# Another table of slots for the side work between the expert jobs of a two-layer hybrid block

## The edit

Only the tables that say in which slot a piece of side work is done are changed, with the order of the PSUM bank's uses that follows from them, and the rule of the fetches. No instruction is added or taken away, and no size changes. By slot (second half m = 1, third half m = 2; pairs are the two batches):

| side work | second half before | after | third half before | after |
|---|---|---|---|---|
| add x | 3, 4 | same | 1, 2 | 0, 1 |
| stats x | 4, 5 | same | 2, 3 | 0, 2 |
| turn x | 6, 7 | 6, 8 | 4, 5 | 3, 5 |
| project, taps | 7, 9 | same | 5, 7 | 4, 6 |
| conv i, gate | 8, 11 | same | 6, 9 | 5, 8 |
| silu | 9, 12 | 8, 11 | 7, 10 | 6, 9 |
| recur | 9, 12 | same | 7, 10 | 6, 9 |
| finish | 11, 13 | 11, 14 | 9, 11 | 9, 10 |
| means | 11, 13 | same | 9, 11 | 8, 10 |
| rms (GpSimd) | 9, 11 | same | 7, 9 | 6, 8 |
| out | 13, 14 | same | 11, 12 | 9, 12 |
| stats y | 13, 15 | same | 11, 13 | 10, 12 |
| root y (GpSimd) | 11, 13 | 11, 12 | 9, 11 | 8, 9 |
| turn y | 15, 17 | same | 13, 15 | 12, 14 |
| logits, softmax, exp | 18 | same | 16 | 15 |
| top, first | 19 | 18 | 17 | 15 |
| second, weigh | 20 | 19 | 18 | 16 |
| ranks, slots | 21 | same | 19 | 17 |
| scale | 20, 21 | same | 19, 20 | 17, 19 |
| spread | 22 | same | 20 | 18 |
| lanes | 22, 23 | same | 20, 21 | 18, 19 |
| number, ids, experts | 23 | same | 21 | 19 |

In the first half logits moves from slot 7 to 8, and nothing else. In the last half the two adds move from slots 4, 5 to 5, 6. Jobs are fetched after the return of the job 8 before (9 before it), and the first ones of the second half from return 15 on (17 before), those of the last half from return 64 on (66 before). The first two hunks of the diff only break lines differently and are left out.

```diff
@@ -1220,36 +1220,41 @@
         TAIL = [81, 82, 85, 87]
         IN_HEADS = {'sums0': 31, 'moments0': 32, 'apply0': (34, 39), 'turn0': 44, 'sums1': 48, 'moments1': 49, 'apply1': (50, 51),
                     'turn1': 54, 'logits': 59, 'softmax': 60, 'exp': 60, 'top': 61, 'first': 62, 'second': 63, 'ranks': 64, 'weigh': 64,
-                    'scale0': 65, 'scale1': 66,
-                    'slots': 65, 'spread': 66, 'spread2': 67, 'high': 67, 'lanes0': 68, 'lanes1': 69, 'number': 70,
-                    'ids': 71, 'experts': 72, 'sums2': 73, 'moments2': 74, 'apply2': (77, 78), 'turn2': 80}
+                    'scale0': 65, 'scale1': 66, 'slots': 65, 'spread': 66, 'spread2': 67, 'high': 67, 'lanes0': 68, 'lanes1': 69,
+                    'number': 70, 'ids': 71, 'experts': 72, 'sums2': 73, 'moments2': 74, 'apply2': (77, 78), 'turn2': 80}
         FIRST_FETCH = 58
         ROOTS_IN_HEADS = {26: 0, 39: 1, 59: 2}
-        IN_FIRST = {'stats': 4, 'apply': 5, 'turn': 6, 'logits': 7, 'softmax': 8, 'exp': 8, 'top': 9, 'first': 10, 'second': 11,
-                    'ranks': 12, 'weigh': 12, 'scale': (12, 13), 'slots': 13, 'spread': 14, 'lanes': (15, 16), 'number': 17,
-                    'ids': 17, 'experts': 18, 'taps': 19}
-
-
-        def later(first, scale):
-            at = {'add x': (0, 1), 'stats x': (1, 2), 'apply x': (2, 3), 'turn x': (3, 4), 'project': (4, 6), 'taps': (4, 6),
-                  'conv f': (4, 7), 'tanh': (5, 8), 'conv i': (5, 8), 'gate': (5, 8), 'silu': (6, 9), 'recur': (6, 9),
-                  'squares': (7, 10), 'finish': (8, 10), 'means': (8, 10), 'out': (10, 11),
-                  'stats y': (10, 12), 'apply y': (11, 13), 'turn y': (12, 14),
-                  'logits': 15, 'softmax': 15, 'exp': 15, 'top': 16, 'first': 16, 'second': 17, 'ranks': 18, 'weigh': 17,
-                  'scale': scale, 'slots': 18, 'spread': 19, 'lanes': (19, 20), 'number': 20, 'ids': 20, 'experts': 20,
-                  'root x': (-2, -1), 'rms': (6, 8), 'root y': (8, 10)}
-            return {k: tuple(n + first for n in slots) if type(slots) is tuple else slots + first for k, slots in at.items()}
-
-        IN_LATER = {1: later(3, (17, 18)), 2: later(1, (18, 19))}
-        LAST_SLOT = {0: JOBS, 1: 24, 2: JOBS, 3: JOBS}
-        ADDS_IN_LAST = (4, 5)
-
-
-        X_USES = [("turn", 1, 0), ("turn", 1, 1), ("logits", 0), ("ranks", 0), ("number", 0), ("turn", 1, 2), ("turn", 1, 3),
-                  ("logits", 1), ("ranks", 1), ("number", 1)]
-        for m in (1, 2):
-            X_USES += [("turn", 2, 2 * m - 2), ("turn", 2, 2 * m - 1), ("gate", 2 * m - 2), ("gate", 2 * m - 1), ("means", 2 * m - 2), ("means", 2 * m - 1),
-                       ("turn", 3, 2 * m - 2), ("turn", 3, 2 * m - 1), ("logits", m + 1), ("ranks", m + 1), ("number", m + 1)]
+        IN_FIRST = {'stats': 4, 'apply': 5, 'turn': 6, 'logits': 8, 'softmax': 8, 'exp': 8, 'top': 9, 'first': 10, 'second': 11,
+                    'ranks': 12, 'weigh': 12, 'scale': (12, 13), 'slots': 13, 'spread': 14, 'lanes': (15, 16), 'number': 17, 'ids': 17,
+                    'experts': 18, 'taps': 19, 'root': 2}
+
+        IN_SECOND = {'add x': (3, 4), 'stats x': (4, 5), 'apply x': (5, 6), 'turn x': (6, 8), 'project': (7, 9), 'taps': (7, 9),
+                     'conv f': (7, 10), 'tanh': (8, 11), 'conv i': (8, 11), 'gate': (8, 11), 'silu': (8, 11), 'recur': (9, 12),
+                     'squares': (10, 13), 'finish': (11, 14), 'means': (11, 13), 'out': (13, 14), 'stats y': (13, 15), 'apply y': (14, 16),
+                     'turn y': (15, 17), 'logits': 18, 'softmax': 18, 'exp': 18, 'top': 18, 'first': 18, 'second': 19, 'ranks': 21,
+                     'weigh': 19, 'scale': (20, 21), 'slots': 21, 'spread': 22, 'lanes': (22, 23), 'number': 23, 'ids': 23, 'experts': 23,
+                     'root x': (1, 2), 'rms': (9, 11), 'root y': (11, 12)}
+        IN_THIRD = {'add x': (0, 1), 'stats x': (0, 2), 'apply x': (2, 3), 'turn x': (3, 5), 'project': (4, 6), 'taps': (4, 6),
+                    'conv f': (4, 7), 'tanh': (5, 8), 'conv i': (5, 8), 'gate': (5, 8), 'silu': (6, 9), 'recur': (6, 9),
+                    'squares': (7, 10), 'finish': (9, 10), 'means': (8, 10), 'out': (9, 12), 'stats y': (10, 12), 'apply y': (11, 13),
+                    'turn y': (12, 14), 'logits': 15, 'softmax': 15, 'exp': 15, 'top': 15, 'first': 15, 'second': 16, 'ranks': 17,
+                    'weigh': 16, 'scale': (17, 19), 'slots': 17, 'spread': 18, 'lanes': (18, 19), 'number': 19, 'ids': 19, 'experts': 19,
+                    'root x': (-1, 0), 'rms': (6, 8), 'root y': (8, 9)}
+        IN_LATER = {1: IN_SECOND, 2: IN_THIRD}
+        LAST_SLOT = {0: 23, 1: 24, 2: 23, 3: 23}
+        ADDS_IN_LAST = (5, 6)
+
+
+        X_USES = [("turn", 1, 0), ("turn", 1, 1), ("logits", 0), ("ranks", 0), ("number", 0), ("turn", 1, 2)]
+        for s in range(JOBS):
+            X_USES += [use for key, use in (("turn", ("turn", 1, 3)), ("logits", ("logits", 1)), ("ranks", ("ranks", 1)), ("number", ("number", 1)))
+                       if IN_FIRST[key] == s]
+        for m, table in IN_LATER.items():
+            for s in range(JOBS + 3):
+                X_USES += [("turn", 2, 2 * m - 2 + k) for k in range(2) if table["turn x"][k] == s]
+                X_USES += [use for k in range(2) for key, use in (("project", ("gate", 2 * m - 2 + k)), ("finish", ("means", 2 * m - 2 + k)),
+                                                                 ("turn y", ("turn", 3, 2 * m - 2 + k))) if table[key][k] == s]
+                X_USES += [(key, m + 1) for key in ("logits", "ranks", "number") if table[key] == s]
 
         def bank_x_tensor(*which):
 
@@ -1905,7 +1910,7 @@
 
         def between_pool(m, s):
 
-            if m == 0 and s == 2:
+            if m == 0 and s == IN_FIRST["root"]:
                 norm_root(1, 3)
             if m in (1, 2):
                 at = IN_LATER[m]
@@ -1924,7 +1929,7 @@
 
 
             m, s = divmod(J, JOBS)
-            return (J - ROWS, max(17 + s // 2, J - 9), max(2 * JOBS - 1, J - 9), max(3 * JOBS - 3 + s // 2, J - 9))[m]
+            return (J - ROWS, max(15 + s // 2, J - 8), max(45, J - 8), max(64 + s // 2, J - 9))[m]
 
         def jobs_pool():
```

More of the change, by code:

```diff
@@ L852, in build @@
         PARTS_VECTOR = {4: 3, 5: 4, 8: 7, 9: 8}
-        FRONT = {'totals': 1, 'parts': 2, 'rows': {3: 1, 4: 2, 5: 3}, 'differences': 6, 'clear': {1: 5, 3: 6},
-                 'bounds': {5: 2, 6: 3}, 'most': 7, 'scale': 8}
+        FRONT = {'totals': 1, 'parts': 2, 'rows': {3: 1, 4: 2, 5: 3}, 'differences': 6, 'clear': {1: 5, 3: 6}, 'bounds': {5: 2, 6: 3},
+                 'most': 7, 'scale': 8}
         T_STARTS = 10
```

2 lines of the change are left out of this document (1 added, 1 removed).

## The program it belongs to

```python
x = x + attention(layernorm(x))   # 16 heads of 8, squared scores, gated decay, causal
x = x + experts(layernorm(x))     # softmax router over 8 experts, top 2, hidden 352
x = x + recurrent(layernorm(x))   # three projections, causal conv of 4 taps, h = f*h + i, rms, out
x = x + experts(layernorm(x))     # the same weights again
```

```python
scores = softmax(x @ gate_w.T)
_, sel = top_k(scores + expert_bias, 2)
order  = argsort(sel_flat, stable=True)
routed = x[token_idx] * top_scores_sorted
h      = silu(routed_e @ w1[e]) * (routed_e @ w3[e])
out    = scatter_add(h @ w2[e])
```

## The kernel as it stood

| | us |
|---|---|
| time, median of 3 executions | 537.16 (537.08 to 539.8) |
| profiled execution, first to last instruction (span) | 534.2 |
| median less span | 3.0 |
| start of the first job on TensorE | 217.3 |
| start of jobs 23, 46, 69 (second, third, last half) | 284.5, 377.0, 461.7 |
| start of the last job, 91 | 516.0 |

### Its profile

One profiled execution on the slowest core, in us unless ns is written; L12 is line 12 of the kernel. 1 busy time (PEld: TensorE's weight loads), 2 busy tenths in 40 slices (PEclk: granted clock), 3 DMA queues, 4 the chain that ended last, 5 costly groups with the idle time before them and its releaser, 6 DMA issues. The chain is left out here.

```text
span 534.2 us, 11420 instructions
## 1 busy us (share of the span) xinstructions
PE 427.9 (80%) x3805; PEld 321.2 (60%) x3822; DVE 330.9 (62%) x799; ACT 333.2 (62%) x624; POOL 310.0 (58%) x333
## 2 busy tenths in 40 slices
PE   3777798778787766998798798975799895699990
PEld 2455576556565554786576567753577774477770
DVE  5988889969957887154641678547377757132112
ACT  2486699899895868556754275564366565255550
POOL 5345385764663338676457576724567752667771
PEclk9796899999998679899999799897799998999996
DMA  7344353273369411112311312103311222151324
GB/s 156 82 110 92 89 115 74 79 141 55 88 158 293 100 42 42 41 45 43 113 41 49 109 50 37 34 21 117 106 34 44 38 40 95 36 162 51 56 51 128
DMA packets 36371, 43.50 MB, mean 81 GB/s; under 512 B 5876, under 2 KB 31276, under 8 KB 36292
## 3 DMA queue, kind: packets, MB, share of 16 engines
q1 hardware_dynamic: 30428, 30.70, 22.3%
q0 software_dynamic: 5888, 12.07, 9.2%
HBM read 25.91 MB, written 15.86 MB: 78 GB/s over the span
## 5 line engine op out<-in xcount | busy, mean ns | idle before, releaser
L1490 POOL DMA_INDIRECT token_out<-ysb,id_out x92 | 93.5, 1016 | 75.3 <-ACT ysb L1649 52.4
L1139 POOL TENSOR_TENSOR PP<-PP,E 128x512 f32<-128x512 f32 x64 | 83.1, 1299 | 72.9 <-ACT PP L1092 72.8
L1709 DVE TENSOR_TENSOR hid<-silu,ps 128x352 f32<-128x352 f32 x92 | 47.8, 519 | 114.6 <-PE ps L1571 83.8
L1092 ACT ACTIVATE PP<-A,feps 128x1024 f32<-128x1024 f32 x80 | 93.0, 1163 | 20.8 <-DVE A L1024 20.8
L1024 DVE TENSOR_SCALAR A<-ps 128x1024 int32<-128x1024 int32 x80 | 96.0, 1219 | 15.3 <-PE ps L923 14.0
L1482 POOL DMA_INDIRECT tiled<-scaled_rows,id_in x92 | 89.7, 975 | 26.7 <-issue 21.5
L1550 ACT ACTIVATE turned<-ps 128x512 f32<-128x512 f32 (+2 forms) x104 | 56.9, 547 | 67.8 <-PE ps L1538 63.7
L1568 PE MATMUL ps<-room,turned 128*128 x184 | 75.9, 495 | 11.4 <-ACT silu L1642 9.3
L1584 PE MATMUL ps<-room,turned 128*128 x552 | 79.8, 281 | 3.5 <-ACT ysb L1649 3.1
L1584 PEld LDWEIGHTS ps<-room,turned 128*128 128x128 f32 x552 | 70.8, 196 | 5.6 <-issue 5.2
L1571 PE MATMUL ps<-room,turned 128*128 x184 | 72.5, 477 | 0.0
(11 more groups left out here) (223 smaller groups left out, 640.9 us busy)
## 6 DMA issues: line engine op xcount, KB each, us to landing
parts<-room SPq DMA_DIRECT2D x32, 128.0 KB, 2.4
scaled_rows<-xT SPq DMA_DIRECT2D x8, 512.0 KB, 2.7
yb<-token_out SPq DMA_DIRECT2D x8, 512.0 KB, 4.2
QS<-parts SPq DMA_DIRECT2D x21, 192.0 KB
KS<-parts SPq DMA_DIRECT2D x21, 192.0 KB
room<-in_L_ffn_w_dram SPq DMA_DIRECT2D x2, 1408.0 KB, 8.1
tiled<-scaled_rows,id_in POOLq DMA_INDIRECT x92, 2.7
token_out<-ysb,id_out POOLq DMA_INDIRECT x92, 2.4
```

Of the source, the lines that this page charges most:

```text
L1092: a.activation(PP[:, G % 2, 2 * p:2 * p + 2, :].rearrange("p k t -> p (k t)"), A[:, U % 3, :], ACT.Square, bias=feps[:, G // NG:G // NG + ...
L1139: g.tensor_tensor(w, w, E[:, hh % 4, :], MUL).then_inc(s_PD, 1)
L1490: g.indirect_dma_start(yr_d[m], bass.IndirectOffsetOnAxis(ap=id_out[:, m % 2, s:s + 1], axis=0), ysb[:, J % OUTS, :], None).then_inc(s_ret ...
L1709: v.tensor_tensor(hid[:, J % 2, 0:HID], silu[:, J % 2, :], ps[:, BK_B + J % 2, 0:HID], MUL).then_inc(s_hid, 1)
```

## Timing with the edit

Faster: a run takes 3.5% less time than it did.

| | before | after |
|---|---|---|
| time, median, us | 537.12 (535.42 to 539.8, 4 runs) | 517.91 (517.3 to 520.09, 4 runs) |
| span of the profiled execution | 534.2 | 518.3 |
| start of jobs 1, 23, 46, 69, 91 | 219.47, 284.49, 376.96, 461.73, 516.00 | 221.11, 284.96, 366.04, 447.45, 500.26 |

The ratio is 0.9654 (95% interval 0.9609 to 0.97), so the kernel is 3.5% faster: 19.2 us, where 20.2 were forecast.

The account below looks back on a forecast made before the run. The prediction held that the middle halves lose time to waits and GpSimd's queue decides the last half. Terms of 11.2 us up to the third half and 9.0 after sum to 20.2, taking 537.16 to 517, range 511.5 to 526.5.

Parts of the forecast that it names:

- first half: Routing of the first half: logits in slot 8 lets the table load finish before softmax, exp starts sooner; -1.2 us.
- second half, slots 3 to 8: Return 22 goes 4.7 us sooner, so 2.0 of VectorE's 5.48 us wait for yb stay; -5.7 us.
- slots 8 to 10: Second half: new wait, the first batch's silu holds ScalarE's copy of turn x and job 32's silu; +1.1 us.
- slots 11 to 15: Second half: sooner silu ends the scan's 1.43 us wait, and finish no longer waits 1.44 us; -3.4 us.
- slots 18 to 22 and the boundary: Second half: weights ready before scale, TensorE waits 1.4 instead of 3.30 us; -2.0 us, end otherwise unchanged.
- third and last half: List of rows 8.2 us sooner, fetches after return 64, GpSimd's queue then decides job 91; -9.0 us.
- 42 steps: Last half: 19 returns and 23 fetches on GpSimd from return 64 to row 91's fetch, 1.285 us each.
- A: Rival: the last half gives back the third's gain, one more return before each fetch; 526 us, chance 0.11.
- B: Rival: yb in the second half is no sooner because return 22 stays where it was; 523 us, chance 0.08.
- C: Rival: rows land late in the middle halves, each fetch one step and one return later; 524 us, chance 0.10.
- D: Rival: short new waits keep TensorE at the lower clock, slower from nine more such jobs; twelve give 543, chance 0.04.
- E: Rival: the table changes nothing that decides, waits only move to other engines; 536 us, chance 0.04.

Follow-up runs that it names:

- e7: Kernel after with the second half's top and first choice back in slot 19, second choice and weights in slot 20; 519.1 us, ratio 0.9677.
- e6: Kernel after with the second half's second finish back in slot 13 instead of 14; 518.14 us, ratio 0.9654.
- e5: Kernel after with the silu of the second half's first batch back in slot 9 instead of 8; 518.98 us, ratio 0.9669.
- e9: Kernel before with the third half's new table and the last half's new fetch line (from return 64 on); 527.73 us, ratio 0.9821.
- e10: Kernel after with the old fetch rule in the last half alone (fetches from return 66 on); 525.81 us, ratio 0.9775.
- e4: Kernel after with the fetch rule of before in all halves; 525.47 us, ratio 0.978.

## Afterwards

### Why the prediction was right, and where it was off

Term by term, relative to job 1:

| term | forecast | trace of after |
|---|---|---|
| first half | -1.2 | -1.17 |
| second half, slots 3 to 8 | -5.7 | -5.89 |
| slots 8 to 10 | +1.1 | +0.96 |
| slots 11 to 15 | -3.4 | -3.46 |
| slots 18 to 22 and the boundary | -2.0 | -3.00 |
| third and last half | -9.0 | -4.82 |
| sum | -20.2 | -17.38 |

**First and second half: right, with their mechanisms.** The first four terms are within 0.2 us, and each has its row: the exp waits for softmax and not for the table, return 22 comes at 286.8 on before's clock, the wait for yb is 1.97, means waits 1.08. e7 confirms what the choices are worth, and e6 that the slot of finish is worth nothing. e5 puts the price of the new wait in slot 8 at 0.5, not 1.1. The fifth term is 1.0 larger than forecast: 1.6 by job 45, and 1.4 more at the boundary to job 46 (14.74 us for 16.14), which I had left as it was.

Those 1.4 are not the wait for the weights that the term was about. The list of rows is 0.6 later behind job 45 than before (10.53 and 9.91), and the fetch of row 46 lands after 2.72 us instead of 4.72. Over the 14 traces this landing comes in two groups: 4.7 to 5.0 us in the seven where SyncE's load of yb is issued 0.49 to 0.65 us after the fetch, and 2.7 to 3.8 in the seven where it is issued 0.75 to 0.93 after it. No run moved the load by itself, so a cause is not shown, but the forecast had no step for it: this part of the number is luck.

**Third and last half: the mis-sized term.** Here the mechanism held and the size did not. Split at return 64, the second piece is right: 60.9 us were forecast from there to job 91 (446.1 to 507.0), and five traces with the new rule and its first fetch behind return 64 show 60.06 to 60.19. In after, the fetch of row 91 is issued 53.5 behind return 64 where 54.6 were forecast, and job 91 starts 6.7 later where 6.3 were. The first piece is where it went: 69.1 us were forecast from job 46 to return 64 (376.96 to 446.1), and after shows 74.03. In e5, e6, e9 and e10 it is 70.3 to 71.3, so 1.2 to 2.2 us are my error in working out the jobs. The other 2.7 to 3.8 us are put down to the two stretches at the lower level (2.1 and 1.7 between after and e10), which the forecast had only as one of its bounds ("455 if the clock falls in the wait for lanes"). From job 46 to job 91 e5, e6 and e9 take 131.2 to 131.4 us, a term of -7.7; in e5 and e6 both stretches are short, in e9 only the first.

Part of this is where one cuts. The sooner job 46 of after and its slower start behind it go together: from job 45 to job 50 after takes 27.49 us, e5 and e6 27.51 and 27.60, and e10 26.08. Counted from job 45, over the boundary that the forecast left unchanged, its 9.0 stand against 6.2 in after, 7.2 and 7.3 in e5 and e6, and 8.9 in e9; up to job 45 the forecast of 11.2 met 11.15.

**A rule that I misread.** The prediction says, and the sentence ahead of it too, that the last half's fetches stand 8 behind. The diff has J - 9 for the last half, as before; J - 8 holds in the second and third half alone. So the 42 steps are 41 (returns 65 to 82 and 23 fetches), and rival A's "one more return ahead of each fetch" does not exist there. The 41 steps took 53.48 us, 1.304 each and not 1.285; 42 x 1.285 = 54.0 was near it because the two errors point opposite ways, which is luck. What the line does change is which return the fetches of rows 69 to 79 stand behind, and e9 shows that this decides how much of a sooner list reaches the end. The forecast took it for granted.

**The median and the trace.** The trace is 2.8 us short of the forecast, the medians 1.0. The trace of after is that of its longest execution, with both stretches at the lower level; its other executions have spans of 515.5 to 516.7. Which of them had those stretches can't be read without their traces. So the 1.0 by medians is no better founded than the 2.8 of the trace, for which the terms are known.

**The rivals.** A: the last half, from return 64 on, gives nothing back; job 69 to job 91 takes 52.8 us, just over the 52.2 named as the sign (443.8 to 496). B: id_in lets the first fetch go at 271.64 and return 22 is where it was forecast; not so. C: real in small. Away from the first jobs TensorE waits for two landings in the middle halves, 0.20 us for row 43 (named as the tightest) and 0.27 for row 63:

```profile
339.55 0.33 PE L1543 MATMUL ps<-ident,tiled 128*128 128x128 f32 x1 [0.20 <-DMA tiled<-scaled_rows,id_in]
...
417.43 0.33 PE L1543 MATMUL ps<-ident,tiled 128*128 128x128 f32 x1 [0.27 <-DMA tiled<-scaled_rows,id_in]
```

The two jobs concerned take 4.55 and 4.62 us, and 4.00 each in e4, which has the same tables with the fetches 9 behind. So the rule 8 back costs 1.2 us there, more than the waits themselves. D: its mechanism is real in small. The mean granted clock of the profiled execution is 0.917, under the 0.92 named as a sign, and the two stretches of the third half are 3.8 us longer than in e10 (3.1 when counted from job 45); at the nine jobs from which it decides it never was, and the second half has a higher clock than before. E is excluded by the ratio. The adds in slots 5 and 6 waited 1.98 us for yb where 0.9 were expected (from 465.9 to 466.8), and nothing behind them was late.

**The page named in the prediction.** The estimate by the Trainium skill (*DMA: Bandwidth & Descriptors*, *Anatomy of one DMA — SWDGE (gpsimd) path*) of 2.15 us for a row's landing stays below this trace: the median is 2.7 again, row 91, on which job 91 depends, took 3.5, and row 86, on the chain, 3.99.

### What to carry to other kernels

When a stream of transfers follows a list that comes sooner, look at what the first few transfers stand behind in their queue: one fetch behind a return that waits for a job of its own half held back 5.6 us that a better table had won. Price a moved step by the stretch between two fixed points on the path, and check both pieces: a sum of steps with two small misreadings came out right, and the jobs ahead of it did not. Before a short wait on TensorE is costed at its own length, look at whether the matmuls behind it in several traces run at the lower level; it can cost as much again. And before a difference at one place of two traces is called a gain, look at the jobs on either side of it: what came sooner at a boundary here was in part slower just behind it.

### What the runs showed of the hardware

- The same instructions with the same waits ran at different levels of TensorE's clock in two executions: after waits of 1.35 and 1.12 us before number the next pair took 1.34 us (1.2 GHz) in after, and after 1.35 and 1.11 us it took 0.85, and the next 0.76, at the upper level, in e10. The four jobs just before took the same in both within 0.04 us each.
- A return or fetch that GpSimd issues takes it about 0.98 us and follows the one before by 0.30; over 41 of them it is 1.304 each, since a few take longer (1.49 and 1.43 at 463.06 and 464.86).
- How long a fetch takes to land differs by its place in the kernel. The median is 2.7 us, but where recorded, rows 87 to 91 land after 3.5 to 3.8 us in every trace, and the first rows of the third half, 46 to 48, after up to 5.4.
- The fetch of row 46 landed after 4.7 to 5.0 us in the seven traces where the first of two 512 KB loads of SyncE was issued within 0.65 us of it, and after 2.7 to 3.8 in the seven where it came 0.75 us or more behind it; no run varied this by itself.
